# Second graph's target scores spread by TensorE, all sides on ScalarE, score weights by one matmul, four engine orders rewritten

## What was changed

The second graph's target scores are spread by TensorE into four PSUM banks of that graph, and all eight heads' sides are made by ScalarE from PSUM. The trip through DRAM and the VectorE sides go. The score columns of the weights come from one matmul of the transposed W, now loaded in one transfer with W and the head vectors laid out by head; ScalarE evicts them. The mean's factor 1/N moves from a scaled copy of W into the eviction. Loads and the calls of all four engines are reordered.

```diff
@@ loads @@
-            load_x(0, 0)
-            sync.dma_start(w0c[:, 0:F], w0).then_inc(s_heads_in, 16)
-            load_x(1, 0)
-            load_x(1, 1)
+            sync.dma_start(x_in[0][:, cut_of(0), :], x[0, :, cut_of(0), :]).then_inc(s_x[0][0], 16)
+            sync.dma_start(x_in[1][:], x[1]).then_inc(s_x[1][0], 16)
+            sync.dma_start(edge_in[:], edges_in).then_inc(s_edges_in, 16)
             load_adj_t(0)
-            sync.dma_start(edge_in[:], edges_in).then_inc(s_edges_in, 16)
             sync.dma_start(last_sb[:], last_in).then_inc(s_last_in, 16)
             load_adj_t(1)
+            sync.dma_start(rows_sb[:].rearrange("p a f -> p (a f)"), rows.partition_broadcast(P)).then_inc(s_rows_in, 16)
             load_adj(0)
+            load_adj(1)
             sync.dma_start(w1_sb[:], w1_nodes).then_inc(s_w1, 16)
             sync.dma_start(b1_sb[:], b1).then_inc(s_b1_in, 16)
-            spread_dst()
-            load_adj(1)
@@ ScalarE @@
-            act.dma_start(rows_sb[:].rearrange("p a f -> p (a f)"), rows.partition_broadcast(P)).then_inc(s_heads_in, 16)
+            act.dma_start(heads_sb[:], heads).then_inc(s_heads_in, 16)
+            def score_weights():
+                act.wait_ge(s_wa_ps, 1)
+                A.mul(score_w[:, 0:HEADS], score_ps[:, 0:HEADS], -1.0)
+                A.copy(score_w[:, HEADS:2 * HEADS], score_ps[:, HEADS:2 * HEADS]).then_inc(s_w0, 1)
-                A.copy(mean[g][:], bank(g, B_PROJ + 1)[:, 2 * COLS:2 * COLS + F]).then_inc(hv_ok, 1)
+                A.mul(mean[g][:], bank(g, B_PROJ + 1)[:, 2 * COLS:2 * COLS + F], 1.0 / N).then_inc(hv_ok, 1)
             def sides(g, h, k):
-                if g == far:
-                    act.wait_ge(s_dst[h], 16)
-                    scores = dst_far[h].rearrange("p (n t) -> p t n", t=T)
-                else:
-                    act.wait_ge(dst_ps, h + 1)
-                    scores = dst_ps_of[h].rearrange("p (t n) -> p t n", t=T)
+                act.wait_ge(dst_ps[g][h], 1)
+                scores = dst_ps_of[g][h].rearrange("p (t n) -> p t n", t=T)
@@ GpSimd: head_products and head_means removed; add_bias first, own_blocks later @@
             deviation(0, 0, 1)
-            head_products()
-            head_means()
+            add_bias(0)
+            add_bias(1)
             deviation(0, 1, 0)
             deviation(0, 1, 1)
-            own_blocks(0)
@@ VectorE: head_weights and far_sides removed @@
-                if (g, h) == (far, FAR_HEAD):
-                    dve.wait_ge(side_far_ok, T)
-                    signs, shift = side_far, ALU.logical_shift_left
-                else:
-                    dve.wait_ge(side_ok, side_no(g, h) + 1)
-                    signs, shift = side[side_no(g, h) % 2], ALU.logical_shift_right
+                dve.wait_ge(side_ok, side_no(g, h) + 1)
@@ TensorE @@
+            def score_weights():
+                pe.wait_ge(s_heads_in, 16)
+                mm(score_ps, w0_t, score_w, start=True, stop=True).then_inc(s_wa_ps, 1)
             def dst_rows(g, h):
+                elif g == far and h < 2:
+                    pe.wait_ge(hv_ok, nth(far))
+                elif (g, h) == (far, 2):
+                    pe.wait_ge(side_ok, HEADS)
+                elif (g, h) == (far, 3):
+                    pe.wait_ge(top_ok, nth(far))
@@ ScalarE order: sums among the sides @@
             sides(0, 2, 0)
+            projected(1)
+            sides(0, 2, 1)
+            low_weights(0)
+            row_sums(0)
             weights(1)
-            low_weights(0)
-            sides(0, 2, 1)
             sides(0, 3, 0)
@@ TensorE order @@
             head(1, 3)
+            sums_across(0)
             h1_transposed(0)
+            product_ath(0)
             product_ah(0)
-            product_ath(0)
-            sums_across(0)
-            h1_transposed(1)
-            product_ath(1)
             sums_across(1)
             relation(0, 0)
             relation(0, 1)
             relation(0, 2)
             product_ah(1)
+            product_ath(1)
+            h1_transposed(1)
```

More of the change, by code:

```diff
@@ L73, in cut_of, with graph_kernel @@
     return slice(h * HALF, (h + 1) * HALF)
-def graph_kernel(nc, x, adj, adj_t, mask, rows, w0, w1_nodes, edges_in, b1, last_in, out):
+def graph_kernel(nc, x, adj, adj_t, mask, rows, heads, w1_nodes, edges_in, b1, last_in, out):
     ctx = ExitStack()
@@ L92, in graph_kernel @@
         shift_c = sb("shift_c", [P, 1])
[L93 to L97, removed]
+        rows_sb = sb("rows_sb", [P, 2, F])
+        heads_sb = sb("heads_sb", [P, COLS + F])
+        w0c, score_w, w0_t = heads_sb[:, 0:COLS], heads_sb[:, F:COLS], heads_sb[:, COLS:COLS + F]
         w1_sb = sb("w1_sb", [P, RELS, F])
@@ L215, in side_no @@
         def side_no(g, h):
-            return HEADS * g + h - int(g == far and h > FAR_HEAD)
+            return HEADS * g + h
         def sums_of(g, q, a):
@@ L232, in graph_kernel @@
         B_H2T, B_LIN, B_CONV, B_GLT, B_LAP = 0, 2, 0, 2, 0
-        dst_ps_of = (bank(0, 0), bank(0, 3), bank(0, 0), bank(far, 0))
+        dst_ps_of = ((bank(0, 0), bank(0, 3), bank(0, 0), bank(far, 0)),
+                     (bank(far, 1), bank(far, 2), bank(far, 0), bank(far, 3)))
+        score_ps = bank(far, B_TOP)[:, 0:2 * HEADS]
         norm_ps = bank(far, B_TOP)[0:2, 0:2 * F]
-        s_x = [[sem(f"s_x{g}{h}") for h in range(HALVES)] for g in range(GRAPHS)]
+        s_x = [[sem("s_x00"), sem("s_x01")], [sem("s_x1")] * HALVES]
         s_adj = [sem(f"s_adj{g}") for g in range(GRAPHS)]
         s_adj_t = [sem(f"s_adj_t{g}") for g in range(GRAPHS)]
-        s_heads_in, s_edges_in, s_w1, s_b1_in, s_last_in, s_mask = (
-            sem(n) for n in ("s_heads_in", "s_edges_in", "s_w1", "s_b1_in", "s_last_in", "s_mask"))
+        s_heads_in, s_rows_in, s_edges_in, s_w1, s_b1_in, s_last_in, s_mask = (
+            sem(n) for n in ("s_heads_in", "s_rows_in", "s_edges_in", "s_w1", "s_b1_in", "s_last_in", "s_mask"))
         s_norm_ps, s_norm_sb, s_norm_out, s_norm = (sem(n) for n in ("s_norm_ps", "s_norm_sb", "s_norm_out", "s_norm"))
-        s_dst_out = sem("s_dst_out")
-        s_dst = [sem(f"s_dst{h}") for h in range(HEADS)]
+        dst_ps = [[sem(f"dst_ps{g}{h}") for h in range(HEADS)] for g in range(GRAPHS)]
         s_store = sem("s_store")
         y_ok = [sem(f"y_ok{c}") for c in range(len(PIECES))]
-        s_ident, s_const, s_wa, s_w0, s_w0_mean, s_mix, s_c_ps, s_c, s_c_out, s_rows, s_b1, s_w3, s_units = (
-            sem(n) for n in ("s_ident", "s_const", "s_wa", "s_w0", "s_w0_mean", "s_mix", "s_c_ps", "s_c", "s_c_out", "s_rows",
+        s_ident, s_const, s_wa_ps, s_w0, s_mix, s_c_ps, s_c, s_c_out, s_rows, s_b1, s_w3, s_units = (
+            sem(n) for n in ("s_ident", "s_const", "s_wa_ps", "s_w0", "s_mix", "s_c_ps", "s_c", "s_c_out", "s_rows",
                              "s_b1", "s_w3", "s_units"))
@@ L322, in spread_norm_rows @@
                                ).then_inc(s_norm, 16)
[L324 to L330, removed]
             def store(c):
@@ L571, in _ @@
             deviation(0, 0, 1)
-            head_products()
-            head_means()
+            add_bias(0)
+            add_bias(1)
             deviation(0, 1, 0)
             deviation(0, 1, 1)
-            own_blocks(0)
-            edge_parts(0)
-            add_bias(0)
             low_values(0, 0)
-            edge_parts(1)
             low_values(0, 1)
-            laplace_weights()
-            edge_parts(2)
-            own_blocks(1)
             hi_values(1, 0)
             low_values(1, 0)
+            edge_parts(0)
             rest_of_values(1, 0)
             hi_values(1, 1)
+            rows_without_edges(0, 0)
+            edge_parts(1)
+            edge_parts(2)
+            edge_parts(3)
             low_values(1, 1)
-            edge_parts(3)
             rest_of_values(1, 1)
-            add_bias(1)
-            rows_without_edges(0, 0)
             rows_without_edges(0, 1)
-            bias_with_edges()
-            centered_weights()
             deviation(1, 0, 0)
+            degree_sums(0)
             deviation(1, 0, 1)
-            add_b1(0)
             rows_without_edges(1, 0)
             rows_without_edges(1, 1)
-            degree_sums(0)
+            degree_sums(1)
+            laplace_weights()
             deviation(1, 1, 0)
             deviation(1, 1, 1)
+            own_blocks(0)
+            bias_with_edges()
             degrees(0)
-            degree_sums(1)
+            conv_bias(0)
+            degrees(1)
+            add_b1(0)
             node_scales(0)
-            conv_bias(0)
+            conv_bias(1)
+            node_scales(1)
+            deviation(2, 0, 0)
+            centered_weights()
             laplace_bias(0)
[L610 to L613, removed]
             conv_scale(0, 0)
@@ L618, in _ @@
             conv_scale(0, 1)
+            own_blocks(1)
             deviation(2, 1, 0)
+            deviation(2, 1, 1)
             conv_scale(1, 0)
```

(255 more changed lines are left out.)

55 lines of the change are left out of this document (15 added, 40 removed).

## The program it belongs to

```python
h = relu(layernorm(x))
hh = einsum('bnd,dhf->bnhf', h, W)                 # 4 heads of 32
e_src, e_dst = einsum(hh, a_src), einsum(hh, a_dst)
e = leaky_relu(e_dst[:, :, :, None] + e_src[:, :, None, :], 0.2)
attn = softmax(where(adj > 0.5, e, -1e9))          # over source nodes
x = x + attn @ hh + bias
# layer 1: x += max over 7 relations (A, A^T, shifts, eye) of A_r (h W_r + edge term) + b
# layer 2: x += relu(mask * D^-1/2 (adj + I) D^-1/2 (h W2^T + b2))
# layer 3: x += softplus(h W_self + (I - s_out adj s_in) h W_neigh), h with gamma and beta
```

## The kernel as it stood

| | |
|---|---|
| median of 3 runs | 111.05 us (110.39 to 112.29) |
| profiled execution, span of the slowest core | 108.9 us |
| spans of the 8 cores | 106.4 to 108.9 us |
| TensorE matmul busy | 87.6 us (80%) |
| VectorE busy | 84.1 us (77%) |
| GpSimd busy | 66.3 us (61%) |
| ScalarE busy | 55.2 us (51%) |
| first transposed adjacency, in the chain that ended last | lands at 13.2 us |
| first graph's scores on VectorE | begin at 14.3 us |
| first graph's edge marks on VectorE | begin at 18.1 us |

### Its profile

How to read it: one execution, slowest core, us unless ns; L and a number is a source line. 1 busy time by engine, 2 the same in 40 slices (tenths; PEclk the granted TensorE clock), 3 DMA queues, 4 the chain that set the end, 5 groups by cost and what they waited for, 6 DMA issues and landing times.

```text
span 108.9 us, 2591 instructions; the slowest of 8 cores (106.4 to 108.9 us)
## 1 busy us (share of the span) xinstructions
PE 87.6 (80%) x932; PEld 66.9 (61%) x932; DVE 84.1 (77%) x261; ACT 55.2 (51%) x122; POOL 66.3 (61%) x114
## 2 busy tenths in 40 slices
PE   2950799776974765666998999999999999999950
PEld 1220777675964755665443566557677989799950
DVE  4643666999979999999999004943999999897781
ACT  3011029875869996999968330002010342537681
POOL 3224864995999269947589999493033044728820
PEclk9999999999999999999999999999999999999999
DMA  3989998411998310000000000000000000000023
GB/s 74 125 198 288 322 328 305 188 13 11 87 341 331 81 39 11 0 6 0 0 0 0 0 0 0 3 6 0 0 0 0 0 0 0 6 0 0 0 96 96
DMA packets 4200, 8.04 MB, mean 74 GB/s; under 512 B 1110, under 2 KB 2653, under 8 KB 3677
## 3 DMA queue, kind: packets, MB, share of 16 engines
q1 hardware_dynamic: 3901, 7.50, 23.5%
q10 hardware_dynamic: 288, 0.39, 2.5%
HBM read 7.35 MB, written 0.54 MB: 73 GB/s over the span
## 4 chain that ended last, share of the span: by engine, by line
PE 37%; DVE 19%; POOL 16%; issue 12%; DMA 10%; ACT 3%; SPq 2%; POOLq 0%; DVEq 0%
DMA adj_tr<-in_adj_t 10%; PE ps L1453 5%; PE ps L1428 5%; PE ps L1403 5%; PE ps L1442 3%; PE ps L1400 3%; PE ps L1401 3%; PE ps L1376 3%; PE ps L1383 3%; POOL adj_own L460 3%; POOL val L401 3%; POOL rstd L375 3%; DVE att L1007 2%; DVE side_far L955 2%; DVE x L1014 2%
## 5 line engine op out<-in xcount | busy, mean ns | idle before, releaser
L375 POOL TENSOR_TENSOR rstd<-ve,half_neg 128x2 f32<-128x2 f32 x16 | 11.9, 761 | 13.1 <-DVE ve L884 12.8
L1344 PE MATMUL ps<-val,late 128*128 128x66 bf16 x128 | 12.8, 193 | 6.8 <-DVE late L969 6.0
L1344 PEld LDWEIGHTS ps<-val,late 128*128 128x128 fp8e4 x128 | 11.8, 96 | 7.7 <-DVE late L969 6.9
L1026 DVE TENSOR_REDUCE hv<-ps 128x128 f32<-128x896 f32 x8 | 8.7, 1083 | 10.1 <-PE ps L1404 10.0
L1344 PE MATMUL ps<-rest,late 128*128 128x66 bf16 x128 | 12.7, 193 | 0.0
L1344 PE MATMUL ps<-part_lo,late 128*128 128x66 bf16 x128 | 12.7, 193 | 0.0
L1344 PEld LDWEIGHTS ps<-part_lo,late 128*128 128x128 fp8e4 x128 | 12.0, 97 | 0.0
L1344 PEld LDWEIGHTS ps<-rest,late 128*128 128x128 fp8e4 x128 | 11.9, 96 | 0.0
L688 ACT ACTIVATE side<-ps,sd 128x512 fp8e4<-128x512 f32 x16 | 9.9, 684 | 1.8 <-PE ps L1314 1.1
L727 ACT COPY h0t<-ps 128x256 f32<-128x256 f32 x4 | 1.5, 372 | 13.7 <-PE ps L1411 13.7
L1453 PE MATMUL ps<-rest,adj_tr 128*128 128x128 f32 x64 | 7.7, 278 | 0.4 <-DVE rest L1058 0.4
(11 more groups left out here) (166 smaller groups left out, 285.6 us busy)
## 6 DMA issues: line engine op xcount, KB each, us to landing
adj_tr<-in_adj_t SPq DMA_DIRECT2D x2, 1024.0 KB, 10.8
adj_in<-in_adj SPq DMA_DIRECT2D x2, 1024.0 KB, 11.1
w_sb<-in_w_nodes SPq DMA_DIRECT2D x1, 448.0 KB, 13.3
x_in<-in_x SPq DMA_DIRECT2D x3, 128.0 KB, 8.0
out_y<-late SPq DMA_DIRECT2D x3, 128.0 KB, 1.7
rows_sb<-in_rows ACTq DMA_DIRECT2D x1, 256.0 KB, 3.0
b_sb<-in_b SPq DMA_DIRECT2D x1, 256.0 KB, 13.2
h1t<-dst_dram SPq DMA_DIRECT2D x1, 256.0 KB, 7.2
```

The costliest lines, as they stand in the source:

```text
L375: G.tensor_tensor(rstd[n][g][:, cut], ve[n][g][:, cut], half_neg[:, cut], ALU.pow).then_inc(pow_ok[n], 1)
L1026: V.tensor_reduce(best[g][:, k, :], banks(g, B_REL[k], 2).rearrange("p a n -> p (a n)")[:, 0:RELS * F] .rearrange("p (r f) -> p f r", f=F) ...
L1344: last = mm(bank(g, B_HEADS[q][i // 2])[:, o:o + VAL], pos[g][h][:, t, i * P:(i + 1) * P], parts[g][n][:, t, h, :], start=False, stop=(i % ...
```

## Timing with the edit

The edit cost 1.5% of the run time.

The changed kernel takes 112.33 us (median of 4 runs, 111.7 to 112.8) where the kernel before took 110.97 us in the same comparison: ratio 1.0153, 95% interval 1.0094 to 1.0212. It is 1.5% slower. The forecast was 102.0 us. The ratios in this document come from the fast executions alone (in some, part of the chip runs slower), with the kernel before measured anew beside each group of runs (medians 110.92 to 111.61 us), so they are not quotients of the medians given.

A forecast was written before the change was run, and what follows sets the result against it. Bounds: TensorE's front wait for GpSimd's scaled head weights, and VectorE's pace between 20 and 60 us. Sum: 111.05 - 3.9 - 5.1 - 1.5 + 1.5 = 102.05 us, rounded to 102.0 us; range 98.5 to 106.0 us.

The forecast's parts named there:

- the front, 3.9 us less: Before the first projection: TensorE no longer waits for GpSimd's scaled copy of the head weights, 3.9 us less.
- 5.1 us less by the sides that VectorE no longer makes: Between 20 and 60 us, where VectorE sets the pace: its four far sides go, 5.1 us less.
- 1.5 us more by TensorE's extra transposes and by waits for side buffers: Cost set against the gains: 16 small transposes and waits between ScalarE's two side buffers and VectorE, 1.5 us more.
- 1.5 us less, by relations put into TensorE's gaps: First graph's relations run ahead of the second graph's products, filling TensorE's gaps at 50 to 60 us: 1.5 us less.
- The rival that was named: Early row sum on ScalarE ahead of a late adjacency starves VectorE; both savings become waits: 111.5 us; not faster, 0.10.

## Looking back

### Why the prediction was wrong

**The main cause.** The change made the kernel 1.5% slower (112.33 against 110.97 us) because its new GpSimd order puts the addition of the bias rows ahead of the second graph's `rstd`, while its new load order puts those rows behind 2 MB of transposed adjacencies. The rows landed at 18.4 us, and VectorE and TensorE stood still 8.3 us each. (`rstd` is the reciprocal standard deviation of the first normalization, which VectorE needs before TensorE can transpose and project that graph.) With the rows loaded early and nothing else changed the kernel took 107.06 us, 4.5% less than the kernel before; with the additions moved behind `rstd` and the loads left alone, 107.97 us, 3.7% less; and the same wait put into the kernel before cost it 6.9%, 119.86 us.

**The step that failed: the front, 3.9 us less.** The front is all that lies before the first attention product. The prediction read TensorE's 3.9 us wait for GpSimd's scaled head weights as the gain, bounded by the adjacency's landing at 13.2 us. In the profile the first attention product came 8.4 us later instead (31.4 against 23.0 us). Two things were missed. First, the diff moved the load of `rows_sb` behind both transposed adjacencies and `add_bias` ahead of `deviation(0, 1, 0)`; both lines were in view, and the pair was not put together. Second, even without that the term was not there: with the score weights by matmul alone in the kernel before, the first projection began 3.7 us earlier, and the kernel took 111.11 us (ratio 1.0038), because VectorE then waited 3.4 us for the small edge table, with the scores behind it in its order, and TensorE 5.7 us for VectorE. The wait that ended last in a stretch had another one right behind it. Nor did the early rows bring the term back: the front then took 26.1 us, still 3.1 us more than before, with GpSimd waiting 6.8 us for the rows and TensorE at a granted clock of 0.50 and 0.51 from 19 to 25 us. What each of the two costs there stays open.

**The middle: 5.1 us less by the sides that VectorE no longer makes, 1.5 us more by TensorE's extra transposes and by waits for side buffers, and it was more.** From the first to the last attention product took 27.1 us before and 20.8 us with the change, 6.3 us less where the two terms say 3.6 us; with the rows loaded early 20.6 us. The reading that VectorE sets the pace there fits this, but no run moved the sides alone: the 5.1 us are VectorE's busy time in them, and what the reordered calls gave was not tried. No cost of 1.5 us shows. All sides on ScalarE, at 705 ns from PSUM, did not starve VectorE: in that order of calls it was busy 9.69 us of the ten from 30 to 40 us.

**After attention: 1.5 us less, by relations put into TensorE's gaps.** Measured 58.8 us before and 58.6 us after, so the term was mis-sized: 0.2 us and not 1.5 us. With early rows and the old order of products and relations put back, the kernel took 111.21 us instead of 107.06 us, and the rest of the kernel 64.1 us instead of 58.6 us. The new order holds off a loss, since TensorE now reaches the second graph's product before that graph's h is ready and would idle 2.8 us there; it is hardly a gain on the 58.8 us of before.

**The rival that was named** had the right form, an order of four in-order engines that turns the savings into waits, and nearly the right time, 111.5 us. It was given a chance of 0.10 in all for not faster, and it looked for the late operand on ScalarE (an adjacency) and not on GpSimd (the bias rows). Only one of the two savings it speaks of turned into a wait; that its time came out near was luck.

**The sum.** Forecast -3.9 - 3.6 - 1.5 = -9.0 us. The profiled spans say +8.4 - 6.3 - 0.2 = +1.9 us. Against the forecast terms the front missed by 12.3 us, the middle by -2.7 us, the rest by 1.3 us.

**The clock's part.** After the 8.3 us of idle time the granted clock from 20 to 30 us was 0.53, near the level of 1.2 GHz. With TensorE kept busy through the wait by 34 idle matmuls it was 1.00, and the stretch from the second graph's transposes to the first attention product took 6.5 us instead of 9.0 us. The kernel took 112.20 us (ratio 1.0118), not told apart from the change's 1.0153, as the idle matmuls ran on to 23.7 us, past the wait. The clock is not the main part of the loss: with the rows loaded early it was 0.50 and 0.51 from 19 to 25 us (with the change 0.50 from 22 to 29 us), and the front was 5.3 us shorter all the same. The Trainium skill, TensorE: Matmul & The Clock Gate, section "What's actually happening", says that the default state is throttled and activity releases the throttle; the trace agrees, with 0.53 after idling and 1.00 when filled.

### What to carry to other kernels

When a diff reorders loads and calls, go through each in-order engine's first calls and ask for each which load it waits for and what now stands ahead of that load in its queue; one early call with a late operand stops every engine behind it. A saved wait is worth only the distance to the next wait in the same stretch, so read the landing times of all operands there, the small ones too. When one stage gets shorter, look again at the order of the stage behind it, as the gap that work used to fill may now lie elsewhere.

### What the runs showed of the hardware that was not expected

- How late a small load lands differed widely with its place among the loads. In the kernel before the four rows (256 KB) on ScalarE's queue landed 3.0 us after their issue; with two rows (128 KB) on the same queue, behind the head weights and issued 0.5 us later, it was 11.0 us; on SyncE's queue behind both transposed adjacencies 14.9 us. Which of its neighbours held the early rows up was not tried. The Trainium skill, DMA: Bandwidth & Descriptors, section "Issuing engines are not separate DMA queues", says that transfers from all issuing engines run on the same 16 DMA engines and interleave; the 11.0 us on ScalarE's queue, which carried none of the adjacencies, fits that.
- Short gaps can cost clock too. With the old order of products put back, after idle times of 1.95 and 0.87 us and 0.5 us of work between them, eight matmuls of 512 columns took 6.14 us instead of 3.60 us, and the granted clock in that ten was 0.82.
- The clock column can miss a slow stretch. In the kernel before it reads 1.00 from 12 to 16 us, and the eight projection matmuls there took 2.15 us where eight of the same shape took 1.09 us from 18.9 us on, which is the ratio of the two levels, 1.2 and 2.4 GHz.
